# Edge counts of a graph layer: SBUF to SBUF by 25 transfers a tile instead of through DRAM

## The chip, the cores and the metric

One core of a Trainium2 chip runs the whole program. The metric is device time in microseconds (us), the median of 3 runs of the kernel. The profile is of one more execution of the same program.

## The reference, cut to what matters

The input is `x` (1250 nodes x 1024) and 40,000 edges `src`, `dst`, sorted by `dst`. The first layer is a graph convolution, the second a mixture-of-experts attention block of 16 heads with an MLP behind it; each has its residual.

```python
h = einsum('nd,od->no', layernorm(x), W) + b
deg = zeros(n).at[row].add(1.0)            # the edges and one self edge per node
norm = deg[row]**-0.5 * deg[col]**-0.5
x = x + segment_sum(norm[:, None] * h[col], row)
x = x + attention_and_mlp(layernorm(x))    # 16 heads, 8 experts
```

The kernel writes the segment sum as a product with a dense 1250 x 1250 matrix A of edge counts, which it has to build from the edge list first. The change lies in that building.

## The kernel before

The nodes are ten tiles of T = 125. For each tile b of destination nodes, the edges of its five windows of WD = 25 nodes are counted by one-hot products. An edge has the key `dst * 5 + (src >> 8)` and the low part `src & 255`. VectorE builds two one-hot vectors of each edge (L907, L909), TensorE multiplies them (`count`, L1632), and window v's sums stand in PSUM as 125 keys x 256 low parts. A window's 125 keys are 25 nodes x 5 high parts of `src`, so one node's row of 1280 counts lies spread over five partitions, and has to be brought into one partition. That is the relay which the change is about.

Around it, in the order of each engine:

- TensorE: 30 fixed counting steps of tile b (5 windows x LEAD 6) with the transform of tile b - 1 (`W x`, L1648) spread among them, then a loop of further counting rounds, then closing products (L1693) that raise `window_counted`, the turning of the next tile (L1623) and the rest of the transform. After the last tile come `transform(9)`, `degrees(8)` and `degrees(9)` (L1657, L1659: 20 small products a tile, which wait for `a_lo_ready`), and then the aggregation (L1718), which starts once the degrees have gone through VectorE and ScalarE (L987, L1369, L993) into `h_hi` (L1379) and `h_lo` (L1010).
- ScalarE: `take_sums` (L1319) copies the sums from PSUM into `sums_out` (in the profile: h_hi) in three parts, of windows 0 and 1, 2 and 3, and 4. Two tiles' sums have room in `sums_out`, two in `sums_in`. `a_high` (L1325) makes the float16 high half of A from `sums_in` (h_lo).
- VectorE: `add_self(b - 1)` (L920, adds the identity) stands in its queue behind all one-hots of tile b and ahead of those of tile b + 1; `a_low(b - 2)` (L925) in the midst of tile b. After tile 9: `a_low(8)`, `add_self(9)`, `a_low(9)`.
- SyncE (SP): one queue in order. Per tile: load x of tile b + 2 once `turned` allows it, wait for all three parts of the sums, store them to `a_dram`, wait until that has landed, load them back as rows of 1280 into `sums_in`. Behind tile 9 stand the first two x loads of the aggregation, which VectorE wants at L1053.

`copy_rows` (L545, L546) splits each transfer over 125 partitions in one of the first 112 and one of the last 13; it serves the x loads and the relay. Before tile 9's relay has come in, its `a_high`, `a_low` and `degrees` can't run.

Of the kernel before, what the change touches and what calls it, by code (L numbers as in the profile page):

```python
# [8 lines left out]
F32 = mybir.dt.float32  # L9
# [5 lines left out]
N = 1250  # L15
# [7 lines left out]
T = 125  # L23
# [9 lines left out]
VB = T // WD  # L33
NW = N // WD
SRC_LOW = 256
SRC_HIGH = 5
LEAD = 6
STEP = 2
FIXED = VB * LEAD
ROUND = VB * STEP  # L40
RING = 10
SUM_BANKS = (VB + 1) // 2
# [67 lines left out]
def build(nc, x, src, dst, dst_rows, wg, bg, wsel, wqkv, wo, w1, b1, w2, rowvecs, ctab, gtab, rtab, out):  # L110
# [5 lines left out]
    def sem(name):  # L116
        return ctx.enter_context(nc.semaphore(name))

    with ctx:
        ps = ctx.enter_context(nc.psum_tensor("ps", [128, 8, 512], F32))  # L120
        goT_dram = nc.dram_tensor("goT_dram", [H * EX, N], F32, kind="Internal").ap()
        x1_dram = nc.dram_tensor("x1_dram", [N, D], F32, kind="Internal").ap()
        a_dram = nc.dram_tensor("a_dram", [N * SRC_HIGH, SRC_LOW], F32, kind="Internal").ap()


        consts = sb("consts", [128, C_KEPT], F32)
# [72 lines left out]
        sums_out = h_hi[:, 4:9, :].rearrange("p a b -> p (a b)").bitcast(F32)\  # L199
            .rearrange("p (u v c) -> p u v c", u=2, v=VB)  # L200
        tile_copy = h_hi[:, 9, :]
        sums_in = h_lo[:, 0:5, :].rearrange("p a b -> p (a b)").bitcast(F32).rearrange("p (u n) -> p u n", u=2)
# [102 lines left out]
        zeros_ready = sem("zeros_ready")  # L305
        window_counted = sem("window_counted")
        window_out = sem("window_out")
        a_out = sem("a_out")
        a_in = [sem("a_in0"), sem("a_in1")]
        a_self = sem("a_self")  # L310
        x_mean = sem("x_mean")
# [231 lines left out]
        def copy_rows(engine, out_, in_, signal):  # L543

            engine.dma_start(out_[0:MANY], in_[0:MANY]).then_inc(signal, 16)  # L545
            engine.dma_start(out_[MANY:T], in_[MANY:T]).then_inc(signal, 16)  # L546
# [24 lines left out]
        def tile_rows(dram, t):  # L571
            return dram[ds(t * T, T), :]
# [16 lines left out]
        def _(sp):  # L589
# [11 lines left out]
            for b in range(NT):  # L601
                if b + 2 < NT:
                    sp.wait_ge(turned, b + 1)
                    copy_rows(sp, xb[:, b % 2, :], tile_rows(x, b + 2), x_in[b % 2])

                sp.wait_ge(window_out, SUM_BANKS * (b + 1))
                copy_rows(sp, a_dram[b * VB * T:(b + 1) * VB * T, :].rearrange("(v p) c -> p v c", v=VB),
                          sums_out[:, b % 2, :, :], a_out)
                sp.wait_ge(a_out, 32 * (b + 1))
                if b >= 2:  # L610

                    sp.wait_ge(a_lo_ready, b - 1)
                copy_rows(sp, sums_in[:, b % 2, :], a_dram.rearrange("(n s) c -> n (s c)", s=SRC_HIGH)[b * T:(b + 1) * T, :],
                          a_in[b % 2])

            sp.wait_ge(turned, NT)
            for t in range(2):
# [203 lines left out]
        def _(dve):  # L821
# [11 lines left out]
            high = keys[:, 0, 0:NCH].bitcast(I32)  # L833
# [72 lines left out]
            def one_hot(s, column, v, par):  # L906
                dve.tensor_scalar(hot_src[s], iota16[:, VB * PITCH:VB * PITCH + SRC_LOW], edges[:, 0, ds(column, 1)], None,  # L907
                                  ALU.is_equal)
                dve.tensor_scalar(hot_key[s], iota16[:, v * PITCH:(v + 1) * PITCH], keys[:, par, ds(column, 1)], None,  # L909
                                  ALU.is_equal).then_inc(hot_ready, 1)  # L910
# [4 lines left out]

            def add_self(b):

                dve.wait_ge(a_in[b % 2], 32 * (b // 2 + 1))
                own = sums_in[:, b % 2, b * T:(b + 1) * T]
                dve.tensor_tensor(own, own, ident[0:T, 0:T], ALU.add).then_inc(a_self, 1)  # L920

# [23 lines left out]
            for b in range(NT):  # L945
                rounds, before = following
                for number in range(FIXED):
                    v, s = divmod(number, LEAD)
                    slot, again = number % RING, number // RING
                    if b:  # L950
                        dve.wait_ge(hot_used[slot], ROUND // RING * before + FIXED // RING * b + again)
                    elif again:
# [15 lines left out]
                with dve.Fori(0, rounds) as i:  # L968
                    for number in range(ROUND):
                        v, s = divmod(number, STEP)  # L970
# [3 lines left out]
                            skip_runtime_bounds_check_because="the plan keeps every first chunk that far from the end")  # L974
                        dve.wait_ge(hot_used[slot], ROUND // RING * before + ROUND // RING * i + FIXED // RING * (b + 1))
                        one_hot(slot, column, v, b % 2)
                if b + 1 < NT:
                    firsts = firsts_of(dve, b + 1)
                if b >= 1:
                    add_self(b - 1)  # L980
            a_low(NT - 2)
            add_self(NT - 1)
            a_low(NT - 1)

# [289 lines left out]
        def _(act):  # L1274
# [37 lines left out]
            def take_sums(b, part):  # L1312

                act.wait_ge(window_counted, SUM_BANKS * b + part + 1)
                if b >= 2 and part == 0:

                    act.wait_ge(a_out, 32 * (b - 1))
                first, n = 2 * part, min(2, VB - 2 * part)
                act.activation(sums_out[:, b % 2, first:first + n, :].rearrange("p v c -> p (v c)"),  # L1319
                               ps[0:T, part, 0:n * SRC_LOW], ACT.Copy).then_inc(window_out, 1)  # L1320
# [33 lines left out]
            for b in range(NT):  # L1354
                if b >= 1 and b + 1 < NT:
                    tile_statistics(b + 1)
                if b + 1 < NT:
                    normalise_tile(b + 1)
                for part in range(SUM_BANKS):
                    take_sums(b, part)  # L1360
                if b + 1 < NT:
                    high_of_turned(b + 1, 0, 6)
                if b >= 1:
                    keep_raw(b - 1)
                    a_high(b - 1)
# [230 lines left out]
        def _(pe):  # L1596
# [34 lines left out]
            def count(slot, v, start):  # L1631
                pe.matmul(window_sums(v), hot_key[slot], hot_src[slot], start=start, stop=False, skip_group_check=True)\  # L1632
                    .then_inc(hot_used[slot], 1)
# [35 lines left out]
            for b in range(NT):  # L1669
                rounds, before = following  # L1670
                for number in range(FIXED):
                    v, s = divmod(number, LEAD)
                    if b and s == 0 and v % 2 == 0:

                        pe.wait_ge(window_out, SUM_BANKS * (b - 1) + v // 2 + 1)
                    pe.wait_ge(hot_ready, ROUND * before + FIXED * b + number + 1)
                    count(number % RING, v, v % 2 == 0 and s == 0)
# [9 lines left out]
                with pe.Fori(0, rounds) as i:  # L1687
                    for number in range(ROUND):
                        v, s = divmod(number, STEP)
                        pe.wait_ge(hot_ready, ROUND * before + ROUND * i + FIXED * (b + 1) + number + 1)  # L1690
                        count(number % RING, v, False)
# [375 lines left out]
```

## Time and profile before

| | |
|---|---|
| median of 3 runs | 2960.35 us (2959.66 to 2961.55) |
| the profiled execution | 2958.47 us |
| its span | 2956.7 us, 1.8 us lie around it |
| mean granted TensorE clock | 0.987 of full |
| TensorE / VectorE / ScalarE / GpSimd busy | 95% / 67% / 45% / 14% |
| the counting stage | 28 us to 250 us of the span |
| the attention heads | from 428 us to 2.8 ms |

Times are microseconds from the start of the span. A busy share is of the whole span, whose stages have different limits; what a change in the counting stage is worth has to be read there.

### The profile page before, as it was taken

The numbers are of one execution on the slowest core, as the hardware profiler recorded it, in microseconds if no ns is written. First come the engines' busy times: TensorE is split into PE (matmuls) and PEld (weight loads), VectorE is DVE, ScalarE is ACT, GpSimd is POOL, SyncE is SP. The second block draws the span as 40 slices with busy tenths as digits, with TensorE's granted clock in tenths as the row PEclk, the third lists the DMA queues.
The fourth block names the chain that finished last, engine by engine and source line by source line (L and its number), as shares of the span: only waits on it lengthen the run. The fifth ranks groups of instructions, "written<-read, shape, count | busy, mean of one in ns | idle before, by whom it ended". The sixth has DMA issues, their size and how long they took to land.

```text
span 2956.7 us, 53718 instructions
## 1 busy us (share of the span) xinstructions
PE 2812.9 (95%) x20209; PEld 1607.7 (54%) x20209; DVE 1974.3 (67%) x4509; ACT 1331.7 (45%) x2609; POOL 411.6 (14%) x286
## 2 busy tenths in 40 slices
PE   4888978999999999999999999999999999999998
PEld 2444545555555555555555555555555555555544
DVE  7886785757575757575757575757575757575775
ACT  3433443535353535353535353535353535353454
POOL 1001021111010101010101010101010102020340
PEclk9999988999999999999999999999999999999999
DMA  4231235302020203030303030303030303030344
GB/s 133 83 83 54 85 101 101 81 20 81 20 81 19 82 17 83 16 85 15 86 15 86 15 86 15 86 15 86 15 86 15 86 14 87 13 88 12 96 102 114
DMA packets 94387, 181.66 MB, mean 61 GB/s; under 512 B 8451, under 2 KB 56119, under 8 KB 94013
## 3 DMA queue, kind: packets, MB, share of 16 engines
q1 hardware_dynamic: 46300, 121.19, 13.8%
q10 hardware_dynamic: 43664, 41.61, 5.8%
q0 software_dynamic: 4176, 15.49, 2.7%
q8 instruction: 165, 2.70, 0.4%
q14 instruction: 82, 0.66, 0.1%
HBM read 160.98 MB, written 22.40 MB: 62 GB/s over the span
## 4 chain that ended last, share of the span: by engine, by line
PE 76%; DVE 16%; issue 3%; ACT 2%; DVEq 2%; DMA 0%; POOL 0%; ACTq 0%; POOLq 0%
PE ps L1841 25%; PE ps L1808 25%; PE ps L1824 7%; PE ps L1907 4%; PE ps L1872 2%; DVE pT L1161 2%; PE ps L1891 2%; PE ps L1892 2%; DVE h_hi L907 2%; PE ps L1718 2%; PE ps L1988 2%; DVE h_lo L909 2%; DVE mx L1154 1%; PE ps L1966 1%; DVE og L1187 1%
## 5 line engine op out<-in xcount | busy, mean ns | idle before, releaser
L1841 PE MATMUL ps<-wqkv_hi,xT_hi 128*128 128x512 f16 x1280 | 486.1, 380 | 3.2 <-DVE v L1131 3.2
L1808 PE MATMUL ps<-wo_hi,og_hi 128*128 128x512 f16 x1280 | 485.8, 380 | 3.0 <-DVE arena L1167 1.9
L1841 PE MATMUL ps<-wqkv_lo,xT_hi 128*128 128x512 f16 x1280 | 485.6, 379 | 0.0
L1841 PE MATMUL ps<-wqkv_hi,xT_lo 128*128 128x512 f16 x1280 | 485.5, 379 | 0.0
L1808 PE MATMUL ps<-wo_lo,og_hi 128*128 128x512 f16 x1280 | 485.4, 379 | 0.0
L1808 PE MATMUL ps<-wo_hi,og_lo 128*128 128x512 f16 x1280 | 485.3, 379 | 0.0
L1483 ACT ACTIVATE p<-ps,consts 125x500 f32<-125x500 f32 x400 | 269.0, 672 | 259.4 <-PE ps L1892 158.8
L1161 DVE TENSOR_TENSOR pT<-p,pT 125x500 f16<-125x500 f32 x400 | 299.5, 764 | 79.0 <-ACT pT L1485 79.0
L756 POOL TENSOR_TENSOR wo_lo<-stage,wo_hi 128x1024 f16<-128x1024 f32 x64 | 150.3, 2348 | 1329.2 <-ACT stage L1518 1329.2
L1167 DVE SCALAR_TENSOR_TENSOR arena<-ps,arena 125x512 f32<-125x512 f32 x312 | 214.3, 687 | 99.0 <-PE ps L1808 98.9
L1485 ACT ACTIVATE pT<-ps,consts 125x500 f16<-125x500 f32 x400 | 270.1, 675 | 0.0
L1154 DVE TENSOR_REDUCE mx<-ps 125x1 f32<-125x1000 f32 x160 | 190.8, 1193 | 106.0 <-PE ps L1872 105.8
L749 POOL TENSOR_TENSOR wqkv_lo<-stage,wqkv_hi 128x640 f16<-128x640 f32 x120 | 168.7, 1406 | 648.0 <-ACT stage L1506 648.0
L1824 PE MATMUL ps<-wqkv_hi,xT_hi 128*128 128x128 f16 x1280 | 223.0, 220 | 7.8 <-POOL wqkv_lo L769 7.8
L1824 PE MATMUL ps<-wqkv_hi,xT_lo 128*128 128x128 f16 x1280 | 222.8, 220 | 0.0
L1824 PE MATMUL ps<-wqkv_lo,xT_hi 128*128 128x128 f16 x1280 | 222.7, 219 | 0.0
L1841 PEld LDWEIGHTS ps<-wqkv_hi,xT_lo 128*128 128x128 f16 x1280 | 125.2, 98 | 151.7 <-issue 0.8
L1808 PEld LDWEIGHTS ps<-wo_hi,og_lo 128*128 128x128 f16 x1280 | 124.9, 98 | 152.1 <-issue 0.8
L1841 PEld LDWEIGHTS ps<-wqkv_hi,xT_hi 128*128 128x128 f16 x1280 | 125.2, 98 | 142.2 <-DVE v L1131 7.7
L1841 PEld LDWEIGHTS ps<-wqkv_lo,xT_hi 128*128 128x128 f16 x1280 | 125.4, 98 | 132.7 <-issue 0.5
L1891 PE MATMUL ps<-qkT 128*128 128x250 f16 x800 | 194.0, 273 | 3.6 <-ACT pT L1485 3.2
L1892 PE MATMUL ps<-qb,kb 65*128 65x250 f16 x800 | 194.6, 273 | 0.0
(271 smaller groups left out, 4903.5 us busy)
## 6 DMA issues: line engine op xcount, KB each, us to landing
go_b<-goT_dram ACTq DMA_DIRECT2D x160, 250.0 KB, 4.2
stage<-wqkv SPq DMA_DIRECT2D x120, 320.0 KB, 2.9
stage<-wo SPq DMA_DIRECT2D x64, 512.0 KB, 3.9
xb<-x SPq DMA_DIRECT2D x20, 448.0 KB
a_dram<-h_hi SPq DMA_DIRECT2D x10, 560.0 KB
h_lo<-a_dram SPq DMA_DIRECT2D x10, 560.0 KB
x_dram<-xb SPq DMA_DIRECT2D x10, 500.0 KB
x_dram<-rowvecs POOLq DMA_DIRECT2D x10, 500.0 KB, 18.0
```

The costliest lines, as they stand in the source:

```text
L749: pool.tensor_tensor(wqkv_lo[:, c, :], stage[:, c % 2, 0:WQKV], wqkv_hi[:, c, :], ALU.subtract)\
L756: pool.tensor_tensor(wo_lo[:, c - KD, :], stage[:, c % 2, :], wo_hi[:, c - KD, :], ALU.subtract)\
L1154: chain.done(dve.tensor_reduce(mx[:, 0:1], ps[0:T, 0:2, 0:4 * T], mybir.AxisListType.XY, ALU.max))
L1161: dve.tensor_tensor(pT_lo[:, j % 2, 2 * u:2 * u + 2, :, 0:T], p_block(j, u), pT_hi[:, j % 2, 2 * u:2 * u + 2, :, 0:T], ALU.subtract).then_ ...
L1167: dve.scalar_tensor_tensor(into, ps[0:T, 6 + n % 2, :], 1.0 / (SQ * SW), into, ALU.mult, ALU.add)\
L1483: act.activation(p32[:, n % 2, :], scores, ACT.Exp, bias=consts[0:T, C_LNP:C_LNP + 1], scale=1.0 / (SQ * SQ * P ** 0.5))
L1485: act.activation(pT_hi[:, j % 2, 2 * u:2 * u + 2, :, 0:T], scores.rearrange("p (t s c) -> p t s c", t=2, s=CH), ACT.Exp, bias=consts[0:T, ...
L1808: last = pe.matmul(ps[:, 6 + half, :], o_part_[:, j % 2, k, a, :], w_part[:, k, half * HALF:(half + 1) * HALF], start=(k == 0 and o_part_ ...
L1824: last = pe.matmul(ps[:, 2 + i % 2, 0:2 * P], x_part[:, k, i, :], w_part[:, k, 0:2 * P], start=(k == 0 and x_part is xT_hi and w_part is w ...
L1841: last = pe.matmul(ps[:, values_bank(i), :], x_part[:, k, i, :], w_part[:, k, 2 * P:WQKV], start=(k == 0 and x_part is xT_hi and w_part is ...
L1891: pe.matmul(into, qkT[:, 1, 2 * u + a, :], qkT[:, 0, CH * j:CH * (j + 1), 0:T], start=True, stop=False)
L1892: last = pe.matmul(into, kb[:, 2 * u + a, :], qb[:, CH * j:CH * (j + 1), 0:T], start=False, stop=True)
```

## The change

The buffer in DRAM and the two waits on `a_out` go. Each tile's counts go straight from `sums_out` to `sums_in` by 25 transfers, one for each window v and high part: 25 rows of 256 floats (1 KB each, 25.6 KB in all), read from partitions high, high + 5, ..., and written to partitions 25 v to 25 v + 24. SP now waits for part 0 ahead of windows 0 and 1, for part 1 ahead of windows 2 and 3, and for part 2 ahead of window 4, and for nothing between the transfers. The wait for `a_lo_ready` (room in `sums_in`) stands ahead of the first. VectorE waits for all 25 (RELAY = 400 a tile), and ScalarE's wait for room in `sums_out` is now on the landing of the transfers of tile b - 2.

```diff
+VD = T // VB
+RELAY = 16 * VB * SRC_HIGH
-        a_dram = nc.dram_tensor("a_dram", [N * SRC_HIGH, SRC_LOW], F32, kind="Internal").ap()
-        a_out = sem("a_out")
...
-                sp.wait_ge(window_out, SUM_BANKS * (b + 1))
-                copy_rows(sp, a_dram[b * VB * T:(b + 1) * VB * T, :].rearrange("(v p) c -> p v c", v=VB),
-                          sums_out[:, b % 2, :, :], a_out)
-                sp.wait_ge(a_out, 32 * (b + 1))
                 if b >= 2:
                     sp.wait_ge(a_lo_ready, b - 1)
-                copy_rows(sp, sums_in[:, b % 2, :], a_dram.rearrange("(n s) c -> n (s c)", s=SRC_HIGH)[b * T:(b + 1) * T, :],
-                          a_in[b % 2])
+                for v in range(VB):
+                    if v % 2 == 0:
+                        sp.wait_ge(window_out, SUM_BANKS * b + v // 2 + 1)
+                    for high in range(SRC_HIGH):
+                        sp.dma_start(sums_in[v * VD:(v + 1) * VD, b % 2, high * SRC_LOW:(high + 1) * SRC_LOW],
+                                     sums_out[high:T:SRC_HIGH, b % 2, v, :]).then_inc(a_in[b % 2], 16)
...
-                dve.wait_ge(a_in[b % 2], 32 * (b // 2 + 1))
+                dve.wait_ge(a_in[b % 2], RELAY * (b // 2 + 1))
...
-                    act.wait_ge(a_out, 32 * (b - 1))
+                    act.wait_ge(a_in[b % 2], RELAY * (b // 2))
```

## Rows read from the trace of the kernel before

**Rows 1.** The page's span, and busy us of each engine
```profile
span 2956.7 us, 53718 instructions
PE 2812.9 (95%) x20209; PEld 1607.7 (54%) x20209; DVE 1974.3 (67%) x4509; ACT 1331.7 (45%) x2609; POOL 411.6 (14%) x286
```

**Rows 2.** Stretches: one tile's period: length, busy by engine, clock, DMA share, GB/s
```profile
186.85:208.40 21.55, 19.11 (x128) 10.59 (x128) 17.75 (x86) 8.43 (x14) 0.00 (x0) 0.99 0.30 85
```

**Rows 3.** SP's queue over one period (start, duration, line, transfer)
```profile
186.85 0.33 SPq L545 DMA_DIRECT2D a_dram<-h_hi  x1
...
190.86 0.32 SPq L545 DMA_DIRECT2D h_lo<-a_dram  x1
...
191.66 0.35 SPq L545 DMA_DIRECT2D xb<-x  x1
...
208.40 0.33 SPq L545 DMA_DIRECT2D a_dram<-h_hi  x1
```

**Rows 4.** What VectorE and ScalarE do next with the relayed and loaded data
```profile
209.20 0.29 DVE L920 TENSOR_TENSOR h_lo<-h_lo,consts 125x125 f32<-125x125 f32 x1 [2.69 <-issue]
...
212.69 1.06 ACT L1303 ACTIVATE h_hi<-xb 125x1024 f16<-125x1024 f32 x1
```

**Rows 5.** SP's queue after the last tile
```profile
250.43 0.32 SPq L545 DMA_DIRECT2D a_dram<-h_hi  x1
...
254.40 0.32 SPq L545 DMA_DIRECT2D h_lo<-a_dram  x1
...
255.50 0.34 SPq L545 DMA_DIRECT2D xb<-x  x1
```

**Rows 6.** The timeline after the last tile; in brackets idle time before, and its releaser
```profile
249.04 1.36 ACT L1319 ACTIVATE h_hi<-ps 125x512 f32<-125x512 f32 x3 [12.83 <-PE ps L1693]
...
258.94 0.29 DVE L920 TENSOR_TENSOR h_lo<-h_lo,consts 125x125 f32<-125x125 f32 x1 [3.50 <-DMA h_lo<-a_dram]
...
260.55 1.46 DVE L925 TENSOR_TENSOR aT_lo<-h_lo,aT_hi 125x1250 f16<-125x1250 f32 x1 [1.31 <-ACT aT_hi L1325]
...
263.32 0.59 PE L1648 MATMUL ps<-arena,xT_lo 128*128 128x512 f16 x2
...
264.25 0.16 PE L1657 MATMUL ps<-ones,aT_hi 125*128 125x1 f16 x1
...
264.93 0.17 DVE L987 TENSOR_SCALAR many<-ps 125x10 f16<-125x10 f32 x1 [2.92 <-PE ps L1659]
...
271.39 0.61 PE L1718 MATMUL ps<-h_hi,aT_hi 125*128 125x512 f16 x1 [5.88 <-DVE h_lo L1010]
```

**Rows 7.** Line L1319: ns min/median/max, first and last start, forms
```profile
L1319 ACT ACTIVATE h_hi<-ps x30: 392/592/599, 55.7 to 250.0; 125x512 f32<-125x512 f32 x20, 125x256 f32<-125x256 f32 x10
```

**Rows 8.** The first use of the aggregation's x loads
```profile
L1053 DVE SCALAR_TENSOR_TENSOR xb<-ps,dis,xb x10: 1273/1284/1284, 290.3 to 403.2; 125x1024 f32<-125x1024 f32 x10
```

**Rows 9.** What an issue takes on its queue: ns min/median/max
```profile
L632 SPq DMA_DIRECT2D pT<-wqkv x8: 354/432/476, 401.7 to 405.0; - x8
```
```profile
L546 SPq DMA_DIRECT2D xb<-x x20: 385/392/1255, 4.0 to 384.0; - x20
```
```profile
L1437 ACTq DMA_DIRECT2D go_b<-goT_dram x160: 581/635/1600, 483.5 to 2780.8; - x160
```

**Rows 10.** The same eight issues in a row on SP's queue
```profile
401.73 3.71 SPq L632 DMA_DIRECT2D pT<-wqkv  x8
```

**Rows 11.** SP's queue: a store of 125 rows as one transfer, and what waits for it
```profile
291.65 0.26 SPq L635 DMA_DIRECT2D x_dram<-xb  x1
297.85 0.32 SPq L545 DMA_DIRECT2D xb<-x  x1
```

**Rows 12.** Stretches: a tile's store to DRAM, and that single store; columns as in rows 2
```profile
208.40:212.40 4.00, 3.11 (x16) 1.39 (x15) 3.20 (x13) 2.68 (x4) 0.00 (x0) 1.00 0.54 160
291.60:298.00 6.40, 6.40 (x35) 3.43 (x34) 3.16 (x6) 6.10 (x11) 0.00 (x0) 1.00 0.25 83
```

**Rows 13.** DMA issues: count, KB each, median us from issue to landing
```profile
consts<-ctab SPq DMA_DIRECT2D x1, 69.0 KB, 2.2
```

## The prediction

> **What bounds the kernel now.** I read the page first: TensorE is busy 95% of 2956.7 us [rows 1], nearly all of it in the heads, which the change doesn't touch. So the question is only what the relay is worth in the counting stage, some 222 us long, and whatever it does to the start of the aggregation (271.39, [rows 6]) shifts all that follows one for one.
>
> Then the stage by stretches. One tile's period is 21.55 us, with TensorE busy 19.11 and VectorE 17.75 of it; the DMA engines are busy 30% [rows 2]. Here the pair of TensorE and VectorE sets the pace, and no transfer. SP's queue says how the relay lies in that period: store at 186.85, load back at 190.86, x load at 191.66, next store at 208.40 [rows 3]. VectorE comes to the add at L920, the first reader of that relay, at 209.20, and the idle time ahead of it is put down to "issue", not to a DMA [rows 4]. The relay has landed some 14 us earlier.
>
> Last the end of the stage, the one place where a wait ends on the relay: the add of tile 9 waited 3.50 us for the load from DRAM [rows 6]. The reader is to see that this wait isn't on the path. From 258.94 it goes on over ScalarE's high half to the low half, 260.55 + 1.46 = 262.01. TensorE is still in `transform(9)` (last products at 263.32), goes over the 20 products of `degrees(8)`, and comes to tile 9's at 264.25 [rows 6]. So the relay of tile 9 may be 264.25 - 262.01 = 2.2 us later than now before anyone notices, and nothing is gained if it is earlier. From 264.25 on, the degrees go through VectorE (264.93) to the aggregation (271.39), one for one.
>
> **The change, part by part.**
>
> *Removed: the trip through DRAM.* Tile 9's takes from 250.43 to 258.94 [rows 5, 6], 8.5 us. In the other nine it is hidden under the next tile's counting (store at 186.85, read at 209.20). Gain by itself: 0, as the cover at the end is TensorE's transform.
>
> *Moved: the start.* SP may start on part 0 of the sums. ScalarE's three parts take 1.36 us from 249.04, and one large part 0.592 [rows 6, 7], so the first transfer is issued at about 249.04 + 0.59 + 0.03 = 249.66 instead of 250.43. Parts 1 and 2 are there by 250.40, long before SP comes to them.
>
> *Added: 25 issues a tile on SP.* What one costs in a row of its like: the 112 and 13 row issues have a median of 0.39 us for the latter and the eight 320 KB loads 0.43 [rows 9]; eight of them take 3.71 us, 0.46 from start to start [rows 10]. A store of 125 rows took 0.26 [rows 11], which with a gap of 0.04 is the lower bound, 0.30. The upper one is ScalarE's queue, 0.635 and 0.66 with the gap [rows 9]. I take 0.39 + 0.04 = 0.43, since these transfers are small and two-dimensional like those of L546. The last issue starts 24 x 0.43 = 10.3 us after the first: 249.66 + 10.3 = 260.0.
>
> *The landing of the last.* The shortest in the trace is 2.2 us from issue (69 KB, [rows 13]); I take that. 260.0 + 2.2 = 262.2, which is 3.2 us later than 258.94. The low half then ends at 262.01 + 3.2 = 265.2, and `degrees(9)` starts at 265.2 instead of 264.25: **1.0 us lost**. As a formula for a pace p: loss = 249.66 + 24 p + 2.2 + 3.07 - 264.25 = 24 p - 9.3 us, and 0 where that is negative. At p = 0.30 it is nothing, at 0.46 1.7 us, at 0.66 6.5 us.
>
> *The same bytes over fewer engines.* A store of 125 rows as one transfer holds SP for 297.85 - 291.65 = 6.2 us [rows 11]; with the 2.2 us of landing taken off, 4.0 us of movement. In that stretch the engines are busy 0.25 x 16 x 6.40 = 25.6 us together [rows 12], so about 6 of 16 worked: 125 rows go to few engines, where 112 rows go to all. The Trainium skill ("DMA: Bandwidth & Descriptors", section on why a DMA increments its semaphore by 16) says that a transfer issued from SP runs on the largest number of engines, up to 16, that divides its slowest dimension; 125 gives 5, and so would the 25 rows of the new transfers. By that rule the trace agrees. Take five then: each gets 125 packets of 1 KB a tile. A 1 KB packet of the store to DRAM costs 0.54 x 16 x 4.00 / 625 = 0.055 us [rows 12]; 125 x 0.055 = 6.9 us, less than the 10.3 us that the issues take, so SP's pace sets the end. From the other side, a 4 KB packet of the single store costs 25.6 / 125 = 0.205 us; if 1 KB between two partitions cost as much, it would be 25.6 us a tile. I take 0.055, from packets of the same size and the same source.
>
> *What is queued behind the 25 issues on SP.* In the loop, the next x load: now at 191.66, then at about 186.85 - 0.77 + 25 x 0.43 = 196.8, landing some 3 us later, and ScalarE wants it at 212.69 [rows 3, 4]: 13 us of cover. Behind tile 9, the aggregation's x loads: now 255.50, then about 260.4; VectorE wants them at 290.3 [rows 5, 8]. Both cost nothing. Without the cover each later issue would count in full, 5 us.
>
> *The other readers.* Each tile's last count lands at about 186.1 + 10.3 + 2.2 = 198.6, VectorE's add comes at 209.20 [rows 4]: 10.6 us to spare. ScalarE's wait for room is on transfers two tiles back. The wait for `a_lo_ready` is on an operation half a period earlier. All cost 0.
>
> Sum against the profiled execution: span 2956.7 + 1.0 = 2957.7, with the 1.8 around it 2959.5. The runs' median lies 1.9 above the profiled time, so 2961.3 us.
>
> **The rivals.**
>
> *A slower issue.* If an issue of this kind costs what ScalarE's do, 0.66 a piece, the end of the stage loses 6.5 us: 2967. For it: SP has single issues of 1.26 [rows 9]. Against it: its medians are a third lower. The tile periods still hold, as 25 x 0.66 = 16.5 is under 21.55.
>
> *Transfers that outlast the period (the other side).* If the 1 KB packets cost 0.205, or an issue 1 us, a tile's relay takes 25.6 us. From 21.55 / 125 = 0.172 a packet, or 0.86 an issue, it is longer than a period: VectorE then waits at each add. 8 periods x (25.6 - 21.55) = 32 us, and at the end 249.66 + 25.6 + 2.2 + 3.07 - 264.25 = 16 us: together 48, 3009 us. Against it: packets of this size cost a quarter of that in the store.
>
> *Transfers one after the other.* If each had to land before the next went, 25 x 2.2 = 55 us a tile, 8 x 33.5 + 43.5 = 311 us more, 3272. Eight loads issued in 3.71 us [rows 10] speak against it. The same page of the Trainium skill (its section on rules for kernel authors) calls transfers under 64 KB mostly overhead and wants them merged; these have 25.6 KB, and by that section the change goes the wrong way.
>
> *Faster.* VectorE sits idle for 2.69 us ahead of its add [rows 4]. If that came from code or registers held up by the bursts on all 16 engines, up to 8 x 2.69 = 21 us would come back: 2939. But VectorE reads five registers there (`firsts_of`), which explains it without any transfer.
>
> **How the numbers follow.** Forecast (loss of 0 to 3 us) 0.81; slower issue 0.09; relay longer than the period 0.05; one after the other 0.02; faster 0.03. Less than 0.2%, 5.9 us, can't be told from no change. A third of the slower issue's case stays inside it. So faster 0.03, same 0.81 + 0.03 = 0.84, slower 0.06 + 0.05 + 0.02 = 0.13. The range holds the forecast with the runs' own scatter of 1 us each way, and reaches into the slower issue's case: 2959 to 2966. All other cases end on the slow side but one of 0.03, so no second range is needed.
>
> **What would show it.** SP's queue: 25 issues a tile, 0.43 apart, the first ahead of ScalarE's third part. In the loop, the add still waits for "issue". After tile 9 the add starts near 262.2 after a DMA wait of about 7 us, and TensorE waits up to 1 us ahead of L1657 of tile 9. HBM traffic falls by 6.4 MB read and written each. I'm wrong if VectorE's add waits for a DMA in every period, if the issues are over 0.63 apart, or if the period isn't 21.5 us.

## The result, and the profile after

| | us |
|---|---|
| before, median of 7 runs | 2960.35 (2957.2 to 2963.75) |
| after, median of 7 runs | 2968.51 (2967.48 to 2970.94) |
| ratio | 1.0030, 95% interval 1.0019 to 1.0042 |
| forecast | 2961.3, range 2959 to 2966 |

The change costs 8.2 us (5.6 to 12.4 by the interval). It lies on the slow side of the 0.2% that the prediction gave for no change, and outside its range. The page of the changed kernel, its span, its traffic and the group of the new transfers:

```profile
span 2968.3 us, 53928 instructions
...
HBM read 154.58 MB, written 16.00 MB: 57 GB/s over the span
...
h_lo<-h_hi SPq DMA_DIRECT2D x250, 25.0 KB
```

SP's queue in the changed kernel, the period that answers to [rows 3], and the line of all 250 transfers with its issue durations (ns min/median/max):

```profile
188.08 18.04 SPq L613 DMA_DIRECT2D h_lo<-h_hi  x25
206.16 0.44 SPq L545 DMA_DIRECT2D xb<-x  x1
```
```profile
L613 SPq DMA_DIRECT2D h_lo<-h_hi x250: 663/663/873, 56.5 to 270.4; - x125
```

An issue takes 0.663 us, where [rows 9] had 0.39 and 0.43 for other transfers of SP, and 18.04 us go by for 25. It is 0.66 from the first to the last, and behind the last tile the starts are 0.706 apart, so the price doesn't grow along the row, as one might expect of a queue that fills up. It is also past the 0.63 that the prediction named as a sign of being wrong. In the loop this is hidden, as forecast: 18 us are less than a period, and the adds go on as in [rows 4] (8 of them wait for "issue", none for a DMA; only tile 9's waits for its transfers). HBM traffic fell by 6.4 MB each way, as forecast. The chain of what ended last runs through the 25 issues of the last tile:

```profile
253.48 0.67 SPq L613
...
269.73 0.66 SPq L613
270.44 1.99 DMA h_lo<-h_hi
272.44 0.30 DVE h_lo L920
```

And the timeline of the changed kernel behind the last tile, for [rows 6]:

```profile
252.81 1.36 ACT L1319 ACTIVATE h_hi<-ps 125x512 f32<-125x512 f32 x3 [12.84 <-PE ps L1693]
...
267.09 0.59 PE L1648 MATMUL ps<-arena,xT_lo 128*128 128x512 f16 x2
...
272.44 0.29 DVE L920 TENSOR_TENSOR h_lo<-h_lo,consts 125x125 f32<-125x125 f32 x1 [13.23 <-DMA h_lo<-h_hi]
...
275.57 0.18 PE L1657 MATMUL ps<-ones,aT_hi 125*128 125x1 f16 x1 [7.41 <-DVE aT_lo L925]
275.61 1.89 POOL L709 TENSOR_SCALAR wsel_hi<-arena 128x2048 f16<-128x2048 f32 x1 [228.34 <-DVE aT_lo L925]
...
278.44 1.58 DVE L1010 SCALAR_TENSOR_TENSOR h_lo<-xT_hi,dis,h_hi 125x512 f16<-125x512 f32 x1 [0.20 <-ACT h_hi L1379]
...
279.57 4.38 POOL L715 TENSOR_TENSOR wsel_lo<-arena,wsel_hi 128x2048 f16<-128x2048 f32 x1
279.94 4.55 DVE L1010 SCALAR_TENSOR_TENSOR h_lo<-xT_lo,dis,h_hi 125x512 f16<-125x512 f32 x1
...
284.55 1.03 PE L1718 MATMUL ps<-h_hi,aT_hi 125*128 125x512 f16 x2 [7.66 <-DVE h_lo L1010]
```

Counted from ScalarE's first sums of tile 9 (249.04 before, 252.81 here), the add comes after 19.6 us instead of 9.9, and the aggregation after 31.7 instead of 22.35. These 9.4 us are the loss of this trace; the medians lost 8.2, and 9.4 lies inside their interval. (In this one execution the sums themselves were 3.8 us later than in [rows 6]; TensorE's clock was granted at 0.86 between 186 and 208 us, and at 0.97 in the kernel before. e1 and e9 below run the same loop and have the sums at 249.9 and 250.2, so this is no part of the change.)

The pair of lines L715 and L1010 is what the prediction had not looked at. In the kernel before they read:

```profile
262.11 1.89 POOL L709 TENSOR_SCALAR wsel_hi<-arena 128x2048 f16<-128x2048 f32 x1 [215.03 <-DVE aT_lo L925]
...
266.06 4.06 POOL L715 TENSOR_TENSOR wsel_lo<-arena,wsel_hi 128x2048 f16<-128x2048 f32 x1
...
266.93 3.75 DVE L1010 SCALAR_TENSOR_TENSOR h_lo<-xT_hi,dis,h_hi 125x512 f16<-125x512 f32 x1 [0.20 <-ACT h_hi L1379]
270.60 0.74 DVE L1010 SCALAR_TENSOR_TENSOR h_lo<-xT_lo,dis,h_hi 125x512 f16<-125x512 f32 x1
```

The same operation of VectorE takes 3.75 and 0.74 us. The long one ends at 270.68, about half a microsecond after GpSimd's subtraction (270.12). That subtraction is the last of three operations (L709, L713, L715) by which GpSimd splits the weights `wsel` of a later stage into a high and a low half, and the split waits for the relay's end, the low half of tile 9.

### The profile page after: what moved, and what is told of

It is laid out like the page before. It is cut to its first block, busy times and chain, and to the rows that moved or that the text cites. A ratio compares the mean times of both kernels' runs of the same rounds, so it can differ in the third digit from the quotient of the medians.

```text
span 2968.3 us, 53928 instructions
## 1 busy us (share of the span) xinstructions
PE 2816.9 (95%) x20209; PEld 1608.4 (54%) x20209; DVE 1976.5 (67%) x4509; ACT 1332.8 (45%) x2609; POOL 412.2 (14%) x286
## 4 chain that ended last, share of the span: by engine, by line
PE 77%; DVE 16%; issue 3%; ACT 2%; DVEq 1%; SPq 1%; DMA 0%; POOL 0%; ACTq 0%; POOLq 0%
PE ps L1841 25%; PE ps L1808 25%; PE ps L1824 7%; PE ps L1907 4%; PE ps L1872 2%; DVE pT L1161 2%; PE ps L1891 2%; PE ps L1892 2%; PE ps L1718 2%; PE ps L1988 2%; DVE h_hi L907 1%; DVE mx L1154 1%; DVE h_lo L909 1%; PE ps L1966 1%; DVE og L1187 1%
```

## The experiments

Two things were open: what makes an issue cost 0.66, and where the lateness goes from there.

**e1 and e2: where the loss is.** Tile 9 alone by the other way. In e1 the loop's nine tiles are direct:

```diff
+                if b == NT - 1:
+                    sp.wait_ge(window_out, SUM_BANKS * (b + 1))
+                    copy_rows(sp, a_dram[...], sums_out[:, b % 2, :, :], a_out)
+                    sp.wait_ge(a_out, 32)
+                    copy_rows(sp, sums_in[:, b % 2, :], a_dram[...], a_in[b % 2])
+                    continue
                 for v in range(VB):
```

e2 is its mirror: the kernel before, with the 25 transfers for tile 9 alone.

> Tiles 0 to 8 go by the 25 direct transfers, tile 9 alone through DRAM as before. Theory (the loss is all at the end of the stage: 25 issues 0.71 apart after the last tile, loss = 24 x 0.71 - 9.3 = 7.7 us): the time is that of the kernel before, 2960 +- 1.5 us, and tile 9's add comes about 10 us after ScalarE's sums begin. Rival (the direct transfers cost something in each period, by late x loads or by SP's queue): some 7 us of the loss stay, 2967 or more.

> Tiles 0 to 8 go through DRAM as before, tile 9 alone by the 25 direct transfers. Theory (loss at the end only): 2968 +- 1.5 us, with TensorE waiting 7 to 8 us ahead of tile 9's degrees. Rival (loss in each period): about 2961.

Measured: e1 2960.70 us, ratio 1.0001 (0.9992 to 1.0010); e2 2970.35 us, ratio 1.0034 (1.0021 to 1.0046), to 2960.67 of before. The waits of e1 and of e2 around the last tile (who waited for whom, us in total, times, longest):

```profile
DVE h_lo L930 <- DMA h_lo<-a_dram: 4.0, 1, 4.0
```
```profile
DVE h_lo L931 <- DMA h_lo<-h_hi: 13.8, 1, 13.8
...
PE ps L1668 <- DVE aT_lo L936: 8.0, 1, 8.0
```

Nine direct tiles cost nothing that the runs show (at most 3 us by the interval), one at the end costs everything. The rival that the loop pays some 7 us is out. e2 came out above the range that was expected of it: it lost 9.7 us where the prediction's formula (24 p - 9.3, with a pace p of 0.71) has 7.7. By the medians alone this could be scatter (6.2 to 13.6 us); its trace lost 10.0.

**e3: what an issue costs.** Eighteen kinds of transfer behind the last store of the changed kernel, four of each back to back:

```diff
+            for r in range(4):
+                sp.dma_start(acc[0:25, 5 + r, 0:256], acc[0:121:5, r, 0:256]).then_inc(probe_done, 16)
+            sp.wait_ge(probe_done, 64)
+            ...
```

> The changed kernel, and behind its last store 18 kinds of transfer on SP, four of each, and two kinds each on GpSimd's and ScalarE's queues; only their issue durations count. The change's own form is among them (25 rows from every fifth partition, 256 floats), expected at 0.66. Theory A (SP pays for each engine that a transfer does not use): 16 and 32 rows about 0.3 to 0.4, 13 rows 0.4 to 0.5, 25, 5 and 125 rows about 0.66, 1 row more still. Theory B (the step of five partitions): 25 rows in a step of one fall to about 0.35. Theory C (bytes or packets, held back by five engines): 128 floats take half, 512 floats twice as long. Theory D (SBUF on both sides): 25 rows to or from DRAM fall to about 0.3, every SBUF to SBUF form stays at 0.66.

Measured, the lines in order: the change's own form; a step of one partition; 128 floats; 512 floats; 5 rows; 16 rows; 13 rows; 1 row; 25 rows to DRAM; 25 rows from DRAM; 16 rows to DRAM; and 25 rows on ScalarE's queue:

```profile
L705 SPq DMA_DIRECT2D arena<-arena x4: 663/668/751, 2964.3 to 2966.5; - x4
L709 SPq DMA_DIRECT2D arena<-arena x4: 663/663/664, 2968.5 to 2970.6; - x4
L713 SPq DMA_DIRECT2D arena<-arena x4: 663/663/663, 2972.6 to 2974.7; - x4
L717 SPq DMA_DIRECT2D arena<-arena x4: 663/663/664, 2976.6 to 2978.7; - x4
L721 SPq DMA_DIRECT2D arena<-arena x4: 655/655/656, 2981.0 to 2983.1; - x4
L725 SPq DMA_DIRECT2D arena<-arena x4: 585/588/590, 2984.9 to 2986.8; - x4
L737 SPq DMA_DIRECT2D arena<-arena x4: 743/743/765, 2996.6 to 2998.9; - x4
L745 SPq DMA_DIRECT2D arena<-arena x4: 551/586/591, 3005.0 to 3006.9; - x4
L757 SPq DMA_DIRECT2D probe_dram<-arena x4: 276/293/309, 3020.3 to 3021.3; - x4
L761 SPq DMA_DIRECT2D arena<-x_dram x4: 251/300/302, 3022.9 to 3023.9; - x4
L765 SPq DMA_DIRECT2D probe_dram<-arena x4: 312/416/420, 3025.5 to 3026.8; - x4
L1681 ACTq DMA_DIRECT2D arena<-arena x4: 684/710/1335, 3045.8 to 3048.6; - x4
```

Theory D holds for 25 rows: 0.293 to DRAM, 0.300 from DRAM, 0.663 where both sides are in SBUF. Bytes don't count (C: 0.663 at half and at twice the width), nor does the step (B), and the number of rows moves it by little more than a tenth (A: 16 rows 0.588, 13 rows 0.743, 1 row 0.586; 5 rows, a fifth of the packets, 0.655). At 16 rows the gap is smaller, 0.588 against 0.416. Why SP works longer on them can't be read from a trace, which shows only the length. GpSimd issued the same form at 0.534.

**e4: two queues for tile 9.** GpSimd takes windows 3 and 4:

```diff
-                for v in range(VB):
+                for v in range(VB if b < NT - 1 else 3):
...
+            for v in range(3, VB):
+                pool.wait_ge(window_out, SUM_BANKS * (NT - 1) + v // 2 + 1)
+                for high in range(SRC_HIGH):
+                    pool.dma_start(...).then_inc(a_pool, 16)
             pool.wait_ge(a_lo_ready, NT)
```

> The changed kernel with tile 9's relay shared out: windows 0 to 2 on SP (15 transfers), windows 3 and 4 on GpSimd's queue (10, issued side by side with SP's). Theory (the price is one queue's issues, one after the other): SP is through after 14 x 0.71 = 9.9 us, so by the formula the loss is 249.66 + 9.9 + 2.0 + 3.07 - 264.25 = 0.4 us: 2961 +- 1.5. Rival (25 small transfers on five DMA engines take that long, whoever issues them): 2968.

Measured 2962.13 us against 2959.51 of the kernel before, ratio 1.0010 (1.0001 to 1.0019). GpSimd's ten issues and its split, in e4's timeline:

```profile
251.24 5.01 POOL L742 DMA_DIRECT2D h_lo<-h_hi  x10 [203.78 <-ACT h_hi L1328]
265.32 1.89 POOL L710 TENSOR_SCALAR wsel_hi<-arena 128x2048 f16<-128x2048 f32 x1 [9.07 <-DVE aT_lo L934]
```

Most of the loss is gone, as it should be if issues in one row are the price. (On which DMA engines GpSimd's ten ran is not shown here; that packets and bytes don't set the pace is e3's result.) What remains is 2.6 us by the medians (0.3 to 5.6) and 2.3 in the trace, where the formula had 0.4. The low half ended 15.67 us after the sums, 2.7 later than before, and that lateness came through nearly whole, although TensorE waited only 0.5 us for it. So the 2.2 us of cover that the formula takes off seem not to be there; e7 and e9 test it.

**e5: twice the issues, the same bytes.**

```diff
-                    for high in range(SRC_HIGH):
+                    for piece in range(2 * SRC_HIGH):
+                        high, at = piece // 2, piece % 2 * SRC_LOW // 2
...
```

> The changed kernel with every transfer cut in two of 128 floats a row: 50 a tile, the same bytes. Theory (a fixed price per issue, 0.71 whatever the bytes): SP needs 35.4 us a tile for the relay and 0.9 for the x loads, more than the period of 21.6, so SP becomes the bound of the stage; tile 9's last issue at about 56.5 + 8 x 36.3 + 35.4 + 49 x 0.71 = 417, degrees(9) at 422 instead of 264: about 158 us more than before, 3118 +- 10. Rival (the price is that of the bytes or packets over five engines): an issue takes about 0.35 to 0.4, the relay 18 to 20 us, 2968 to 2972.

Measured, in one run: 3117.73 us. SP's first tile in e5, and VectorE's wait for the relay over the stage:

```profile
56.41 35.42 SPq L614 DMA_DIRECT2D h_lo<-h_hi  x50
```
```profile
DVE h_lo L921 <- DMA h_lo<-h_hi: 187.8, 10, 32.3
```

An issue of half the bytes takes as long as before (35.42 / 50 = 0.71 with its gap), so the price is per issue. And 35.4 us a tile are more than the period of 21.55, so here the loop pays too: VectorE waited at every one of the ten adds.

**e6: degrees ahead of the transform's end,** on the kernel before:

```diff
-            transform(NT - 1)
+            transform(NT - 1, range(0, 6))
             degrees(NT - 2)
             degrees(NT - 1)
...
+            transform(NT - 1, range(6, KD))
...
                 aggregate(0, (b,))
+                if b == 0:
+                    pe.wait_ge(h_raw_ready, 2 * NT)
                 aggregate(1, (b,))
```

> The kernel before (relay through DRAM), but TensorE does tile 8's and 9's degrees after six of the eight steps of transform(9), the other two behind them, and ScalarE's copy of that transform moves behind the first h_hi. Theory (the aggregation starts when the degrees are out; a relay is worth something only where no transform stands ahead of them): degrees(9) starts when the low half is out, 262.1 instead of 264.25, and the two steps and the copy fill the wait of 5.9 us ahead of the aggregation: it starts 3 to 3.5 us earlier, 2957 +- 1.5. Rival (VectorE's and ScalarE's halves bound the start of the aggregation, or its first products wait for the moved copy): 2960 or more.

Measured 2959.82 us against 2959.51, ratio 1.0001 (0.9992 to 1.0010): the theory missed, and its rival (2960 or more, VectorE's half bounds the start) fits. The degrees did come earlier, and the aggregation didn't:

```profile
262.27 0.18 PE L1658 MATMUL ps<-ones,aT_hi 125*128 125x1 f16 x1 [0.75 <-DVE aT_lo L925]
...
262.32 1.89 POOL L709 TENSOR_SCALAR wsel_hi<-arena 128x2048 f16<-128x2048 f32 x1 [215.60 <-DVE aT_lo L925]
...
266.65 4.55 DVE L1010 SCALAR_TENSOR_TENSOR h_lo<-xT_lo,dis,h_hi 125x512 f16<-125x512 f32 x1
...
271.25 1.03 PE L1720 MATMUL ps<-h_hi,aT_hi 125*128 125x512 f16 x2 [5.01 <-DVE h_lo L1010]
```

That gave the second theory. In us from ScalarE's first sums of tile 9, out of each kernel's trace:

| | low half out | GpSimd's split starts | degrees read (L987) | aggregation starts | aggregation less split |
|---|---|---|---|---|---|
| before | 12.97 | 13.07 | 15.89 | 22.35 | 9.28 |
| e1 | 13.43 | 13.53 | 15.89 | 22.81 | 9.28 |
| e6 | 13.45 | 13.56 | 14.20 | 22.49 | 8.93 |
| e4 | 15.67 | 15.76 | 16.41 | 24.69 | 8.93 |
| after | 22.70 | 22.80 | 23.49 | 31.74 | 8.94 |
| e2 | 23.31 | 23.41 | 24.10 | 32.34 | 8.93 |

The last column stays within 0.35 us while the degrees move against the split by 2.2 us. That two times go together shows no cause yet, so the split was moved by itself.

**e7, e8, e9: GpSimd's split out of the way.** One wait, on the kernel before (e7), on e6 (e8) and on the changed kernel (e9):

```diff
-            pool.wait_ge(a_lo_ready, NT)
+            pool.wait_ge(a_self, NT - 1)
             pool.wait_ge(sel_in, 16)
```

> The kernel before, with one wait changed: GpSimd's split of wsel (three operations, 8 us) starts when VectorE's add of tile 8 is done, not when tile 9's low half is. Theory P (in all six traces so far the aggregation starts 8.9 to 9.3 us after GpSimd's split starts: the split is released by the relay's end, and VectorE's h_lo at L1010 stands still until it is over): the first h_lo takes 0.74 instead of 3.75 us, the aggregation starts 19.5 us after the sums instead of 22.35, 2.9 us gained: 2956.8 +- 1.5. Rival D (the degrees set the start, as the prediction had it): no change, 2959.7.

> e7 and the order of e6 together: GpSimd's split early, TensorE's degrees ahead of the last two steps of transform(9). Theory P: with the split gone the order is worth something: degrees out 1.7 us earlier, ScalarE's copy (1.1 us) behind: the aggregation starts 17.9 us after the sums, 4.4 us gained on the kernel before: 2955.3 +- 1.5. Rival D: what e6 gave, nothing.

> The changed kernel (25 direct transfers a tile) with GpSimd's split early as in e7. Theory P: now the degrees do set the start, with the 2.2 us of cover that the prediction had: 24 x 0.708 - 9.3 = 7.7 us over e7, and no op of VectorE held up: 2964.5 +- 1.5, about 4 us under the changed kernel. Rival (the split was not in the way of the changed kernel): 2968.5.

| | us | to 2959.73 of before, 95% interval | aggregation after the sums |
|---|---|---|---|
| e7 | 2956.59 | 0.9988 (0.9979 to 0.9997) | 19.35 |
| e8 | 2952.96 | 0.9977 (0.9967 to 0.9987) | 17.30 |
| e9 | 2963.63 | 1.0013 (1.0004 to 1.0022) | 26.97 |

e7's timeline, then e8's, then e9's:

```profile
249.98 1.36 ACT L1319 ACTIVATE h_hi<-ps 125x512 f32<-125x512 f32 x3 [12.84 <-PE ps L1693]
...
253.73 4.07 POOL L715 TENSOR_TENSOR wsel_lo<-arena,wsel_hi 128x2048 f16<-128x2048 f32 x1
...
254.92 4.20 DVE L925 TENSOR_TENSOR aT_lo<-h_lo,aT_hi 125x1250 f16<-125x1250 f32 x1 [5.24 <-ACT aT_hi L1325]
...
267.86 0.75 DVE L1010 SCALAR_TENSOR_TENSOR h_lo<-xT_hi,dis,h_hi 125x512 f16<-125x512 f32 x1 [0.43 <-ACT h_hi L1379]
...
269.33 1.03 PE L1718 MATMUL ps<-h_hi,aT_hi 125*128 125x512 f16 x2 [2.88 <-DVE h_lo L1010]
```
```profile
249.78 1.36 ACT L1319 ACTIVATE h_hi<-ps 125x512 f32<-125x512 f32 x3 [12.84 <-PE ps L1694]
...
267.08 0.60 PE L1720 MATMUL ps<-h_hi,aT_hi 125*128 125x512 f16 x2
...
268.31 0.60 PE L1720 MATMUL ps<-h_hi,aT_hi 125*128 125x512 f16 x2 [0.19 <-ACT xT_lo L1292]
```
```profile
250.17 1.36 ACT L1319 ACTIVATE h_hi<-ps 125x512 f32<-125x512 f32 x3 [12.83 <-PE ps L1693]
...
275.67 0.75 DVE L1010 SCALAR_TENSOR_TENSOR h_lo<-xT_hi,dis,h_hi 125x512 f16<-125x512 f32 x1 [0.43 <-ACT h_hi L1379]
...
277.14 1.04 PE L1718 MATMUL ps<-h_hi,aT_hi 125*128 125x512 f16 x2 [2.88 <-DVE h_lo L1010]
```

With the split early, L1010 takes 0.75 from its first run on in all three. The collision hasn't gone, it has moved: GpSimd's subtraction now meets VectorE's `a_low(8)` (L925), which takes 4.20 us instead of 1.46 in e7 and e8 and 4.40 in e9. There it costs nothing, as VectorE still waits for tile 9's relay behind it.

The direct relay costs 26.97 - 19.35 = 7.6 us of the trace between e7 and e9 (7.0 of the medians): the formula's 24 x 0.706 - 9.3 = 7.6, now that the degrees do set the start and the 2.2 us of cover exist.

The order of e6 is worth something only here: e8 is 3.6 us below e7, came out below its range, and beats both kernels of the change, by 6.8 us and 15.6 us. Its aggregation starts at 267.08, right behind the last two steps of the transform; the wait in front of 268.31 is the one for ScalarE's moved copy, between the products of the first and of the second tile. The stretch ahead of its aggregation explains 22.35 - 17.30 = 5.0 of the 6.8.

What lies behind the start of the aggregation differs from trace to trace as well. From there to the end it is 2685.0 to 2686.4 us in the traces of the kernel before, e1, e2, e4, e6 and e7, and 2683.8 to 2684.0 in those of the changed kernel, e8 and e9. TensorE's granted clock between 290 and 400 us goes with it: 0.98 in all of the first group, 1.00 in all of the second. That the clock is the cause is not shown, nor whether other executions of these kernels fall in the same groups. If they do, it is what makes the 9.4 us at the aggregation 8.2 in the medians.

## Why the prediction was wrong, step by step

- **What bounds the loop**: right. VectorE and TensorE set the period, the relay lies under it, and so do the x loads (e1: no difference).
- **Removed, the trip through DRAM, worth nothing by itself**: right in the loop. At the end an earlier relay would have been worth something, as the step on the cover below implies, but no run has the removal alone.
- **The start on part 0**: right, the issues begin at the end of the first large part (252.81 + 0.61, and 0.06 later).
- **Added, 25 issues at 0.43**: this step failed, and made most of the miss. They cost 0.706 from start to start. The bound of 0.66 from ScalarE's queue was the better value, though not for the reason given; the rows chosen as nearest, L546 and L632, have DRAM on one side, and that is what counts (0.29 and 0.66 in e3 for the same 25 rows). No row before had SBUF on both sides, and the rule "nearest row" had gone by size and queue instead. 24 x (0.706 - 0.43) = 6.6 us. Why SP works longer where both sides are in SBUF stays open.
- **The landing of the last, 2.2 us**: right, it was 1.99.
- **Few engines**: the 25 transfers on few engines didn't limit anything, as forecast; SP's pace set the end (e3: 5 rows cost as much as 25; e5: the same bytes in twice the issues took twice as long).
- **2.2 us of cover under `transform(9)`**: failed. The low half of tile 9 releases GpSimd's split as well, whose subtraction holds up VectorE at L1010, and the aggregation follows the split's start by 9 us in six kernels. The relay's lateness counted from the first microsecond: 9.4 in the trace of the changed kernel, where the formula with the right pace had 7.6. The place was in the queue that the prediction didn't look along: L737 waits on `a_lo_ready`, the very semaphore whose waiters it had to name. The 5.88 us that TensorE waits for L1010 [rows 6] was taken for the way of the degrees, and the duration 3.75 behind it not looked at.
- **The rivals**: the slower issue is the one that came true; it had 0.09. It gave 2967 for starts 0.66 apart. They were 0.706 apart (1.1 us more), and the missing cover is what else the trace lost. That the number of this rival lies so near the medians is in part luck, as it was reckoned with the cover. A relay longer than the period was not what the change did; e5 brought it about, and the loop then paid as that rival has it. One after the other, and the faster case: neither was seen.

## What to carry to other kernels

Before pricing a transfer, find one in the trace with the same two memories, and don't take one for being of the same size or queue; where there is none, as here, give both bounds their weight. 25 issues at the wrong price were most of the miss. Before calling a delay covered, list everyone who waits on the late value, the helpers' queues too, and follow each to whom it can hold up by sharing something other than a semaphore. An operation that takes five times the duration of its siblings on the same line is such a place, and moving what it collides with gained 3.1 us on the kernel before and 4.9 us on the changed one, where the change of the relay gained nothing.

## What the runs showed of the hardware

- An issue on SP costs 0.29 to 0.30 us for 25 rows between SBUF and DRAM, either way, and 0.66 between SBUF and SBUF, at 128, 256 and 512 floats a row. On ScalarE's queue the latter costs 0.71, on GpSimd's 0.53. Other row counts to DRAM cost more than 25: 16 rows 0.42.
- Among SBUF to SBUF forms the count of rows shifts it: 0.59 for 1, 16, 32 or 112 rows, 0.66 for 5 and 25, 0.71 for 20 and 125, 0.73 to 0.74 for 24 and 13.
- VectorE's `scalar_tensor_tensor` with two SBUF inputs, 0.74 us alone, takes 3.75 and 4.55 when GpSimd's subtraction of two SBUF tensors has begun before it, and ends about half a microsecond after that one. Its `tensor_tensor`, 1.46 us alone, took 4.20 behind the same subtraction in e7, and ended 1.3 us after it. With GpSimd idle, L1010 took 0.75 (e7).
- The Trainium skill ("SBUF — State Buffer", section on who interferes with whom) says that a VectorE operation with two SBUF inputs reads the second through an interface that it shares with GpSimd's reads, and that this sharing is an exclusive lock: who comes second is held until the first is through. By that rule the traces agree: each held operation ended less than its own duration after GpSimd's.
